# The end of a decoder layer on one core: the last norm's sums and two places in ScalarE's order

### Which function is being tuned?

```python
def _layernorm(x, axis=-1, eps=1e-05):
    m = jnp.mean(x, axis=axis, keepdims=True)
    v = jnp.var(x, axis=axis, keepdims=True)
    return (x - m) / jnp.sqrt(v + eps)
...
x = _layernorm(x + _L0_attn_ref(x, L0_attn_W_Q, L0_attn_W_K, L0_attn_W_V, L0_attn_W_O), axis=-1)
x = _layernorm(x + _L0_xattn_ref(x, ctx_2048, ...), axis=-1)
x = _layernorm(x + _L0_ffn_ref(x, L0_ffn_router_weight, ...), axis=-1)
return x
...
# _L0_ffn_ref, at its end:
expert_out = jnp.einsum('eti,eih->eth', act, down_proj) + down_proj_bias[:, None, :]
out = jnp.einsum('te,eth->th', scores, expert_out)
```

### What does the change do?

Four things differ. In the last norm VectorE's additions of tiles 1, 2, 3 and 4 also accumulate the row sums (`scalar_tensor_tensor` with `accum_out`), and ScalarE's copies for the sums are gone; ScalarE squares four tiles where it squared three, and VectorE's statistics are taken for tiles 0, 5 and 6. VectorE normalises tile 5 beside tile 6, and the order of squares, norms, inverse deviations and stores is new. In the last expert ScalarE scales the first piece of expert 6 ahead of the high part of the last hidden block. In pair 1 the first copy of a query block goes ahead of the last group of exponentials of pair 0.

```diff
--- before.py
+++ after.py
@@ -96,8 +96,8 @@
         more_b = sb("more_b", [P, 2 * KC])
         more_w = sb("more_w", [P, 3])
         more_id = sb("more_id", [P, 3])
-        fsum = sb("fsum", [P, 3])
-        fsq = sb("fsq", [P, 3])
+        fsum = sb("fsum", [P, 4])
+        fsq = sb("fsq", [P, 4])
         fbias = sb("fbias", [P, NT])
         gu_b = sb("gu_b", [P, NE, 2 * KC])
         x_rows = nc.dram_tensor("x_rows", (NE * ROWS, L), F32, kind="Internal").ap()
@@ -252,7 +252,7 @@
             rz_ok a_hi a_lo row_ok pick_ok topd_ok rtc_ok chosen_ok csum_ok
             tw_ok put_ok slot_ok score_ok more_ok gub_ok gate_ok
             gu_hi gu_lo gu_mm gl_ok up_ok sg_ok pr_ok hh_ok h_hi h_lo dn_hi dn_lo dn_mm
-            xg_mm xg_hi xg_lo y_out sel_ok lo7_ok c_mm c_add fsum_ok fsq_ok fb_ok fin_ok dnb_hi dnb_lo st_hi moreb_ok""".split()
+            xg_mm xg_hi xg_lo y_out sel_ok lo7_ok c_mm c_add fsq_ok fb_ok fin_ok dnb_hi dnb_lo st_hi moreb_ok""".split()
         m = {n: sem(n) for n in names}
         full = [sem(f"bank_full{k}") for k in range(8)]
         free = [sem(f"bank_free{k}") for k in range(8)]
@@ -351,9 +351,10 @@
         HELD = (P, P, 2 * (CAP - 2 * P))
         assert 2 * HELD[2] == P
         SUM_BANK = (0, 1, 2, 3, 5, 6, 7)
-        FIN = (0, 2, 1, 4, 3, 5, 6)
-        FIN_ACT = (1, 3, 5)
-        FIN_DONE = (0, 2, 1, 4, 3, 5)
+        FIN = (0, 1, 2, 5, 3, 4, 6)
+        FIN_ACT = (1, 2, 3, 4)
+        FIN_DONE = (0, 1, 2, 3, 4)
+        FIN_OUT = (0, 1, 2, 3, 5, 4, 6)
 
         def turn_of(n):
             return NT + 3 + FIN.index(n)
@@ -500,11 +501,11 @@
                                 sp.dma_start(more_w[0:rows, k:k + 1],
                                              x_rows[bass.ds(row0 + p0, rows), bass.ds(e + D, 1)]).then_inc(in_more, 16)
             o = out.rearrange("b s d -> (b s) d").rearrange("(n p) d -> p n d", p=P)
-            for n in FIN:
-                if n + 1 < NT:
+            for n in FIN_OUT:
+                if n in FIN_DONE:
                     sp.wait_ge(m["fin_ok"], FIN_DONE.index(n) + 1)
                 else:
-                    sp.wait_ge(m["ln_ok"], NT + 1)
+                    sp.wait_ge(m["ln_ok"], NT + n - 4)
                 sp.dma_start(o[:, n, :], acc[:, n, :]).then_inc(out_done, 16)
             sp.wait_ge(out_done, 16 * NT)
 
@@ -1184,8 +1185,8 @@
                     done_ = nc.scalar.copy(last_q[:, n0:n1], last)
                 done_.then_inc(m["qk_out"], 1)
 
-            def exps(p):
-                for g in range(4):
+            def exps(p, groups=range(4)):
+                for g in groups:
                     act.wait_ge(m["neg_max_ok"], 4 * p + g + 1)
                     if g == 0 and p >= 1:
                         act.wait_ge(m["inv_ok"], p)
@@ -1283,11 +1284,16 @@
                 if j in (1, 3, 5):
                     w_high(1, j // 2)
             for p in range(NP_ - 1):
-                exps(p)
-                if p >= 1:
+                if p:
+                    exps(p)
                     wo_high(p)
+                else:
+                    exps(0, range(3))
+                    qk_evac(1, 0)
+                    exps(0, range(3, 4))
                 for j in range(8):
-                    qk_evac(p + 1, j)
+                    if p or j:
+                        qk_evac(p + 1, j)
                     if j in (1, 3, 5) and p + 2 < NP_:
                         w_high(p + 2, j // 2)
                     if j == 6 and p + 3 >= NP_:
@@ -1427,10 +1433,12 @@
                         dn_high(e, e % 2)
                 for k in splits_at(e, KC):
                     gu_high(e + 1, (e + 1) % 2, k)
+                if not more:
+                    y_evac(e - 1, 0)
                 h_high(e, KC - 1, hT[e % 2])
                 if e:
-                    y_evac(e - 1, 0)
                     if more:
+                        y_evac(e - 1, 0)
                         gather_high(e + 1, 2)
                     y_evac(e - 1, 1)
                 if e and more:
@@ -1461,10 +1469,9 @@
             def last_sums(n):
                 i = FIN_ACT.index(n)
                 act.wait_ge(m["c_add"], n + 1)
-                nc.scalar.activation(unused[:, 0], acc[:, n, :], ACT.Copy, accum_out=fsum[:, i:i + 1])\
-                    .then_inc(m["fsum_ok"], 1)
-                act.wait_ge(m["fsum_ok"], i + 1)
-                nc.scalar.activation(unused[:, 1], acc[:, n, :], ACT.Square, bias=fsum[:, i:i + 1], scale=-float(D),
+                if i >= 2:
+                    act.wait_ge(m["fsq_ok"], i - 1)
+                nc.scalar.activation(unused[:, n % 2], acc[:, n, :], ACT.Square, bias=fsum[:, i:i + 1], scale=-float(D),
                                      accum_out=fsq[:, i:i + 1]).then_inc(m["fsq_ok"], 1)
 
             def last_norm(n):
@@ -1474,13 +1481,12 @@
 
             last_sums(1)
             last_norm(0)
+            last_sums(2)
             last_sums(3)
-            last_norm(2)
             last_norm(1)
-            last_sums(5)
-            last_norm(4)
-            last_norm(3)
-            last_norm(5)
+            last_sums(4)
+            for n in (2, 3, 4):
+                last_norm(n)
 
         @block.vector
         def _(dve):
@@ -2100,18 +2106,21 @@
             def last_add(n):
                 dve.wait_ge(m["c_mm"], n + 1)
                 dve.wait_ge(in_fin[n], 16)
-                nc.vector.tensor_tensor(acc[:, n, :], acc[:, n, :], banks[SUM_BANK[n]][:, :], ALU.add)\
-                    .then_inc(m["c_add"], 1)
+                if n in FIN_ACT:
+                    i = FIN_ACT.index(n)
+                    nc.vector.scalar_tensor_tensor(acc[:, n, :], banks[SUM_BANK[n]][:, :], 1.0, acc[:, n, :], ALU.mult,
+                                                   ALU.add, accum_out=fsum[:, i:i + 1]).then_inc(m["c_add"], 1)
+                else:
+                    nc.vector.tensor_tensor(acc[:, n, :], acc[:, n, :], banks[SUM_BANK[n]][:, :], ALU.add)\
+                        .then_inc(m["c_add"], 1)
 
             def last_stats(n):
-                i = 2 * NT + n // 2
+                i = 2 * NT + (0, 5, 6).index(n)
                 dve.wait_ge(m["c_add"], n + 1)
                 dve.wait_ge(m["mv_ok"], 4 * NT)
                 nc.vector.bn_stats(ln_st[:, n, :], acc[:, n, :]).then_inc(m["mv_ok"], 1)
                 dve.wait_ge(m["mv_ok"], 2 * i + 1)
                 nc.vector.bn_aggr(ln_mv[:, 2, n, :], ln_st[:, n, :]).then_inc(m["mv_ok"], 1)
-                if n + 1 == NT:
-                    summed_eps(5)
                 dve.wait_ge(m["mv_ok"], 2 * i + 2)
                 nc.vector.tensor_scalar(ln_ve[:, 2, n:n + 1], ln_mv[:, 2, n:n + 1, 1], LN_EPS, None, ALU.add)\
                     .then_inc(m["ve_ok"], 1)
@@ -2136,21 +2145,22 @@
             last_stats(0)
             last_add(1)
             last_add(2)
-            last_stats(2)
             last_bias(0)
             last_add(3)
             summed_eps(1)
+            last_add(4)
+            last_bias(1)
+            summed_eps(2)
+            last_add(5)
+            last_stats(5)
             last_bias(2)
-            last_add(4)
-            last_stats(4)
-            last_bias(1)
-            last_add(5)
             summed_eps(3)
+            last_add(6)
+            summed_eps(4)
+            last_bias(3)
+            last_stats(6)
             last_bias(4)
-            last_add(6)
-            last_stats(6)
-            last_bias(3)
-            last_bias(5)
+            normalise(2, 5, turn_of(5), acc[:, 5, :], "ln_ok")
             normalise(2, 6, turn_of(6), acc[:, 6, :], "ln_ok")
```

### What did one profiled run look like?

One profiled execution on the slowest core, in us unless ns is written; L12 is line 12 of the kernel. 1 busy time (PEld: TensorE's weight loads), 2 busy tenths in 40 slices (PEclk: granted clock), 3 DMA queues, 4 the chain that ended last, 5 costly groups with the idle time before them and its releaser, 6 DMA issues.

```text
span 841.2 us, 12659 instructions
## 1 busy us (share of the span) xinstructions
PE 823.8 (98%) x4899; PEld 729.6 (87%) x4899; DVE 483.2 (57%) x924; ACT 319.1 (38%) x718; POOL 110.4 (13%) x98
## 2 busy tenths in 40 slices
PE   9999999999999999999999999999998999999994
PEld 7989898989999898988899888888876988888883
DVE  4536445363645455384861234544678787788765
ACT  4443324242433324352343222122144265555434
POOL 0000000000000000000100000101122245555541
PEclk9999999999999999999999999999995999999998
DMA  9990643615030003003110011110077666676335
GB/s 317 352 324 7 207 137 135 207 44 165 7 101 7 25 5 128 1 6 137 51 38 0 1 37 38 63 37 27 26 262 228 244 199 199 209 192 180 72 56 179
DMA packets 36382, 97.80 MB, mean 116 GB/s; under 512 B 7096, under 2 KB 9656, under 8 KB 33632
## 3 DMA queue, kind: packets, MB, share of 16 engines
q1 hardware_dynamic: 32560, 88.70, 31.5%
q0 software_dynamic: 3760, 8.26, 4.6%
HBM read 64.11 MB, written 31.92 MB: 114 GB/s over the span
## 4 chain that ended last, share of the span: by engine, by line
PE 92%; ACT 2%; DMA 2%; DVE 2%; issue 1%; POOL 0%; POOLq 0%; SPq 0%; ACTq 0%; DVEq 0%
PE bank L321 71%; PE bank L732 3%; PE bank L636 3%; PE bank L766 3%; PE bank L659 2%; PE bank L827 2%; PE bank L718 1%; PE bank L1067 1%; PE bank L1025 1%; PE bank L804 1%; PE bank L853 1%; ACT prob L1194 1%; DMA y_acc<-y,meta 1%; DMA acc<-y_acc 1%; PE bank L891 1%
## 5 line engine op out<-in xcount | busy, mean ns | idle before, releaser
L321 PE MATMUL bank<-w_kv,cT 128*125 128x512 f32 x576 | 143.5, 400 | 0.0
L321 PE MATMUL bank<-xT,w_qkv 128*128 128x512 f32 (+1 forms) x672 | 137.8, 365 | 0.7 <-ACT qT L1184 0.7
L321 PEld LDWEIGHTS bank<-xT,w_qkv 128*128 128x128 f32 x672 | 122.1, 188 | 15.8 <-ACT qT L1184 1.1
L321 PEld LDWEIGHTS bank<-w_kv,cT 128*125 128x125 f32 x576 | 104.2, 186 | 23.7
L321 PE MATMUL bank<-x_g,w_gu 128*128 128x288 f32 x768 | 109.3, 300 | 1.1 <-DVE x_g L1488 1.1
L321 PEld LDWEIGHTS bank<-x_g,w_gu 128*128 128x128 f32 x768 | 105.4, 191 | 2.4 <-issue 1.7
L522 POOL TENSOR_TENSOR ln_rs<-ln_ve,half 128x1 f32<-128x1 f32 (+2 forms) x16 | 11.2, 704 | 619.2 <-DVE ln_ve L1617 604.9
L321 PE MATMUL bank<-w_o,zT 128*128 128x512 f32 x336 | 78.7, 392 | 0.0
L321 PE MATMUL bank<-w_qkv,xT 128*128 128x256 f32 x588 | 77.3, 287 | 0.0
L321 PEld LDWEIGHTS bank<-w_o,zT 128*128 128x128 f32 x336 | 62.4, 188 | 12.7
L321 PEld LDWEIGHTS bank<-w_qkv,xT 128*128 128x128 f32 x588 | 72.2, 191 | 0.0
(11 more groups left out here) (180 smaller groups left out, 1237.1 us busy)
## 6 DMA issues: line engine op xcount, KB each, us to landing
x_rows<-blank SPq DMA_DIRECT2D x9, 2084.0 KB, 15.6
raw_gu<-in_w_gu_dram SPq DMA_DIRECT2D x8, 2048.0 KB, 8.0
raw_w<-in_w_qkv_dram SPq DMA_DIRECT2D x22, 512.0 KB, 8.9
raw_dn<-in_w_down_dram SPq DMA_DIRECT2D x8, 1024.0 KB, 5.3
raw_c<-in_ctx_t_dram SPq DMA_DIRECT2D x8, 750.0 KB, 4.3
raw_o<-in_w_o_dram SPq DMA_DIRECT2D x8, 512.0 KB, 4.4
xg<-x_rows SPq DMA_DIRECT2D x7, 512.0 KB, 6.3
raw_kv<-in_w_kv_dram SPq DMA_DIRECT2D x2, 1024.0 KB, 6.8
```

What stands on the lines that cost most here:

```text
L321: last = nc.tensor.matmul(mm_out, lhs(a, k), rhs(b, k), start=(k == 0 and i == 0), stop=(k == n - 1 and i == 2))
```

### What were the times without the change?

| | |
|---|---|
| time, median of 3 (lowest, highest) | 841.42 us (841.34, 842.05) |
| the profiled execution: its time / its span | 842.99 us / 841.2 us |
| mean granted clock of TensorE, share of full speed | 0.983 |
| busy: PE (matmul) | 823.8 us, 98% |
| busy: DVE (VectorE) | 483.2 us, 57% |
| busy: ACT (ScalarE) | 319.1 us, 38% |
| busy: POOL (GpSimd) | 110.4 us, 13% |
| chain that ended last: share on PE | 92% |

### What was expected?

TensorE was taken to bound the kernel to the end of the experts, then a chain from expert 6's scaled rows to the stores; 841.42 - 0.7 - 0.9 - 1.5 = 838.3 us, range 836.9 to 840.0.

### What happened to the run time?

New time over old: 0.9971, so close to no change.

| | before | after |
|---|---|---|
| median of 8 runs (lowest, highest) | 841.38 us (840.06, 842.78) | 839.09 us (837.94, 839.34) |
| profiled execution: time / span | 842.99 / 841.2 us | 838.92 / 837.1 us |
| busy ACT, DVE | 319.1, 483.2 us | 317.0, 482.5 us |

The ratio after to before is 0.9971, 95% interval 0.9962 to 0.9980: 2.4 us faster, 1.7 to 3.2. The two profiled spans lie 4.1 us apart, more than the medians: the profiled execution of before took 1.6 us more than the median of its kernel.

The account below looks back on a forecast made before the run.

Parts of the forecast that it names:

- The copy of pair 1 goes ahead of a group of exponentials that nobody waits for at once: Ahead of pair 1's matmuls: TensorE's 0.75 us idle, released by ScalarE's copy of the queries, nearly all goes, saving 0.7 us.
- Expert 6, with its first piece scaled earlier: In the chain after the experts: scaled rows and their additions into HBM start earlier, saving 0.9 us, between 0 and 1.5.
- The three norms that stood in a row on ScalarE until 838.01: In the last norm: ScalarE loses three copies and gives a norm to VectorE; ending near 836.5 saves 1.5 us.
- The way to the other side: Last norm: accumulating additions cost 0.74 us more for each of four tiles, ending at 842.2 us; slower was given 0.02.

### Why was the prediction right, and which terms were mis-sized?

The main cause of the 2.4 us is two savings of one microsecond each: the last norm got 1.03 us shorter (11.53 to 10.50 us from the first addition to the last normalising, where no load was late), because the row sums now come with VectorE's additions instead of ScalarE's copies; and TensorE's stop in front of pair 1, 1.02 us, is gone. They make 2.05 us, inside the measured 1.7 to 3.2; the earlier piece of expert 6 can have brought the rest, about 0.4 us, but its own worth isn't settled. The timed ratios say the same, roughly: in the three pairs of kernels that differ in one part alone, the moved copy was worth 0.3, 0.9 and 1.6 us, the new norm 0.8, 0.9 and 2.2 us, and the moved piece -0.1, 0.8 and 1.3 us, each known to about 1 us. The forecast of 838.3 us with a range of 836.9 to 840.0 held the 839.09 us. It had the direction and the mechanism of two of its three terms right; its sum of 3.1 us was 0.7 us too large, and it came that near partly by luck, as one term was 0.3 us too small and another 0.5 us too large.

- *The copy of pair 1 goes ahead of a group of exponentials that nobody waits for at once: 0.7 us.* Right in mechanism, too small. The term was read from the idle time of the matmuls, 0.75 us; the weight load of the same stop idled 1.07 us, the matmuls on its two sides took 0.26 us more as two groups than as one, and with the copy moved the stretch from pair 0's scores to its transpositions shrank from 23.64 to 22.62 us (to 0.01 us in each of the five traces that have the move). None of it was given back: the part from there to the last expert took 746.4 to 746.9 us with or without it.

- *Expert 6, with its first piece scaled earlier: 0.9 us, between 0 and 1.5.* This step failed. The chain behind the piece did move, and by what was forecast: the last indirect addition began 0.97 us earlier against the matmuls, and among executions in which the loads back from HBM were in time, they began 0.75 and 0.93 us ahead of the combination with the piece in its old place, and 1.43 to 1.91 us ahead with it moved. The forecast also named the two limits that the trace then showed, the landing of expert 5's additions and the last piece. But it followed that chain alone to the end of the kernel. VectorE's first addition needs TensorE's combination as well, and in the six traces in which it waited for that, it began 2.32 to 2.34 us behind the combination's start. Where the loads are in time, an earlier load brings nothing; where they are late, as in two of four traces with the old place (first addition 3.58 and 3.94 us behind the start), at most 1.25 to 1.6 us can be won, of which the 0.97 us of the earlier addition explain the larger part only. The move alone took 0.8 us off (0 to 1.6), while undoing it in the changed kernel cost nothing measurable (ratio to before 0.9970 against 0.9971). None of the four traces with the move had a late load, but two late of four without it can be chance: what the move is worth on average stays open.

- *The three norms that stood in a row on ScalarE until 838.01 now end near 836.5: 1.5 us.* Right in mechanism, half as large again as it was. ScalarE had set the end of the old norm (busy 8.73 of the 9.06 us from its first copy to the end), and its work shrank as forecast: three copies and a norm less, a square more, are 1.83 + 0.74 - 0.72 = 1.85 us, and its busy time fell by 2.0 us (8.73 to 6.70). But VectorE's fell only from 9.70 to 9.23 us, of a stretch that became 10.50, and its waits there, 0.38 and 0.44 us, are for GpSimd's inverse deviations: the end went over to VectorE and GpSimd, which the forecast left out of its 1.5 us, and only 1.03 us came off. What more would come off with those two freed, no run shows. With the copies put back into the changed kernel VectorE waits 2.6 us for ScalarE's squares, the norm takes 12.61 us, and the kernel 840.7 us.

- *The way to the other side: the accumulating addition costs twice the plain operation, 842.2 us.* It doesn't. Additions with sums started 0.62 to 0.68 us apart after the change; the first two took 1.31 us together (825.27 to 826.50 + 0.08), two plain ones 1.28 us. The read of the accumulator is a record of 0.08 us of its own. The Trainium skill, page "VectorE: DVE Perf Modes", section "Two Vector instructions with no wait between them", says that an operation that also writes out its accumulator is two instructions; the trace agrees: the second one has a row of its own, of 0.08 us.

The difference of the two traces, 4.1 us, would have misled: 1.26 us of it lies between combination and first addition, and 0.72 us in the norm, both from loads that came late in the one profiled execution of before.

### What carries over to other kernels?

When a reduction can ride on a pass that an engine makes anyway, it takes whole passes off the engine that squares or copies next; look then at whether the first engine, and those that wait for it, have room, since the end can go over to them. Before counting a chain's earlier start as an earlier end, look up the other operand of the operation where the chains meet: it caps the gain. And price a stop of TensorE not by the idle time on the row of its matmuls alone (0.75 us here, where 1.02 us were saved), and compare a stretch between two fixed operations across several traces before believing the difference of two profiled spans.

### What did the hardware show that was not expected?

With the first piece of expert 6 in its old place, the last of the additions into HBM let the loads begin 5.33 and 5.79 us after its start in two executions and 3.88 and 3.70 us in two others, though GpSimd issued the three additions at the same distances from TensorE's matmuls to 0.01 us in all four (6.73, 9.08 and 10.95 us behind the start of the last down projections in two, 6.72, 9.07 and 10.94 in two). In the four executions with the piece moved it was 3.69 to 4.17 us. The two additions ahead of the last took 4.8 to 5.3 us to land in all eight. The chain of the execution with 5.79 us, from the run with only the copy of pair 1 moved (start us, us, what):

```profile
815.88 5.77 DMA y_acc<-y,meta
821.67 2.69 DMA acc<-y_acc
...
824.46 0.70 DVE acc L2108
```

and the chain of the changed kernel over the same place, where the same wait lies hidden behind TensorE:

```profile
819.51 1.85 PE bank L1068 x8
821.36 2.14 PE bank L1133 x9
823.50 0.02 issue
823.52 0.70 DVE acc L2114
```

Two microseconds of spread at the end of an indirect addition are nearly as much as this whole change gained. The Trainium skill, page "DMA: Bandwidth & Descriptors", section "Anatomy of one DMA — SWDGE (gpsimd) path", puts the fixed cost of a DMA issued by GpSimd at about 2 us, mostly the receipt of the last write, and gives it as about constant. The time from issue to release of the last addition here, which holds more than that cost, varies by as much between executions of the same work.

The packet records of the traces point to a part of the reason. In both late executions a packet of 16 KB on the queue that the profile calls instruction (q8) ran for 1.22 and 0.96 us near the end of the last addition, and one last data packet of the additions began just as it ended (at 821.77 against 821.78, and at 820.55 against 820.57 us), 0.5 and 0.9 us after the packets before it had ended. No packet of the additions stood apart like that in the other six executions; in three of the four with the piece moved, all had ended before the 16 KB packet began, and in none of the four with the piece in its old place. That the last packet waited behind the 16 KB packet is not shown, since the records don't say which of the 16 DMA engines ran them; and the end of the last packet came only 0.7 and 1.1 us after the others', so it doesn't account for all of the delay.
